# A six-block decoder in one launch: counts taken two query pairs at a time, a reordered opening, weight splits moved to VectorE, an earlier half of an output projection, a folded norm, and two differently split feed-forwards

### Which function is being tuned?

```python
def L0_attn(x):                       # gated state space, then a LayerNorm and a projection
    u = sigmoid(x @ Wg.T + bg) * (x @ WB.T)
    state_t = exp(A_log) * state_(t-1) + u_t          # a scan over the tokens
    h = states @ WC.T + D * x + x
    return (layernorm(h) * gamma + beta) @ Wout.T + bout

def L0_xattn(x, ctx, indices):        # 16 heads of 16; 64 drawn keys for each query, repeats count
    q = x @ W_q.T
    c_kv = ctx @ W_kv_down.T
    kv = c_kv[indices] @ W_kv_up.T
    return (softmax(q . k / 4) @ v) @ W_out.T

def L0_ffn(x):                        # 8 attention experts, then 8 feed-forward experts
    n1 = layernorm(x) * ln1_w + ln1_b
    q, k, v = (sum over e of rw[e] * (n1 @ proj[e]) for proj in (q_proj, k_proj, v_proj))
    hs = x + sum over e of rw[e] * causal_attention(q, k, v) @ o_proj[e]
    n2 = layernorm(hs) * ln2_w + ln2_b
    return hs + sum over e of rw2[e] * gelu(n2 @ w1[e]) @ w2[e]

def L1_attn(x):                       # a "circuit": running products of cosines
    x1 = layernorm(x + cumprod(cos(x by head))) * gamma1 + beta1
    q = cumprod(cos(x1[..., :16]))
    return layernorm(x1 + relu(q @ w1.T + b1) @ w2.T + b2) * gamma2 + beta2

x = layernorm(x + L0_attn(x))
x = layernorm(x + L0_xattn(x, ctx, indices))
x = layernorm(x + L0_ffn(x))
x = layernorm(x + L1_attn(x))
x = layernorm(x + L1_xattn(x, ctx, ctx))              # gated linear attention over the context
x = layernorm(x + L1_ffn(x))
```

### What does the change do?

- Counting: one matmul takes two pairs of queries. Its stationary operand has the low digits of both (128 columns instead of 64), its moving operand the high digits of both (32 columns instead of 16), and of the four blocks of the result the two on the diagonal are kept. There are 128 matmuls instead of 256. hot_hi is laid out with the queries innermost, so that VectorE writes it contiguously.
- Opening: one packed load holds the gate's weights; the gate is computed on 128 partitions by 256 tokens instead of 64 by 512; the scan and what follows it come ahead of the one-hot rows, which fill the gaps; keys, values and both halves of the queries are projected before the scores begin, where before the second half and the values were projected between the first scores.
- The low parts of the attention experts' weights (wqkv) move from GpSimd, beside the attention, to VectorE at the end of the attention. All six pieces are loaded ahead, each to its own place.
- The half of the output projection that takes the first 128 features is done inside the last group of heads.
- The norm of the experts' input is taken together with the norm before it, from one set of statistics; its scale is worked out from the variance.
- The circuit's weights are split by ScalarE and VectorE between the experts instead of by GpSimd. The first half of the tokens goes through the second matrix of the circuit's feed-forward unsplit (one float32 matmul instead of three), the second half split, its low part taken by VectorE from the bank. b2 is added by a matmul, and gamma and beta of the norms are folded into the two steps of the norm.

The core of the diff (it is long; what is left out follows from these parts):

```diff
-COUNTS = (range(0, 1), range(1, CR // 2 - 1), range(CR // 2 - 1, CR // 2), range(CR // 2, CR))
+COUNTS = (range(0, 1), range(1, 4), range(4, CR))
+BOTH = 2
+HALF_TILE = PAIRS // 2 // BOTH
...
-        hot_hi = e[:, :, :].rearrange("p s q -> p (s q)").bitcast(BF16).rearrange("p (q s v) -> p q s v", s=2, v=HI)
-        hot_lo = [probs[:, :, :].rearrange("p s q -> p (s q)").bitcast(BF16).rearrange("p (v q) -> p v q", v=LO),
-                  keep["room"][:, :].bitcast(BF16).rearrange("p (v q) -> p v q", v=LO)]
+        hot_hi = e[:, :, :].rearrange("p s q -> p (s q)").bitcast(BF16).rearrange("p (v s q) -> p v s q", s=2, v=HI)
+        hot_lo = [probs[:, :, :].rearrange("p s q -> p (s q)").bitcast(BF16)
+                  .rearrange("p (b v q) -> p b v q", b=BOTH, v=LO),
+                  keep["room"][:, :].bitcast(BF16).rearrange("p (b v q) -> p b v q", b=BOTH, v=LO)]
         cntT = sb("cntT", [P, NT, T], BF16)
...
+                sp.dma_start(gate_pack[:, :], a["gate_pack"]).then_inc(gate_w_in, 16)
...
-                for n, ((high, low), _) in enumerate(w_pieces):
-                    pool.wait_ge(high_ready, n + 1)
-                    pool.tensor_tensor(low, staged[n], high.bitcast(F32), ALU.subtract).then_inc(low_ready, 1)
...
+                if slot == 4:
+                    f = plan["gate"]
+                    dve.wait_ge(f.read, f.at(n))
+                    mark(dve.tensor_scalar(gate_d, gate_e, 1.0, None, ALU.add))
+                    settle()
+                    mark(dve.reciprocal(gate_e, gate_d))
+                    f = plan["bx"]
+                    settle()
+                    dve.wait_ge(f.full, f.at(n))
+                    for half in range(2):
+                        own = slice(half * SS, (half + 1) * SS)
+                        ins = dve.tensor_tensor(gated[:, half * HT:(half + 1) * HT], f.ap[own, 0:HT], gate_e[own, :], ALU.mult)
+                    ins.then_inc(f.read, 1)
+                    dve.wait_ge(f.read, f.at(n))
+                    dve.tensor_tensor_scan(states, decay[:, 0:1].broadcast_to([SS, T]), gated, 0.0, ALU.mult, ALU.add)\
+                        .then_inc(states_ready.sem, 1)
                     for v in range(HI):
                         for s in range(2):
                             own = slice(s * KSEL, (s + 1) * KSEL)
-                            dve.tensor_scalar(hot_hi[own, :, s, v], hi_b[own, :], float(v), None, ALU.is_equal)
...
+                if slot == 7:
+                    dve.wait_ge(xd_ready.sem, xd_ready.at(n, 1))
+                    add_to(n, "y", h, h)
+                    statistics(n, pre_steps, h, var_ready)
                     output_row()
-                    yield
-                    yield from one_hot(0, range(LO // 2))
-                if slot == 7:
-                    dve.wait_ge(xd_ready.sem, xd_ready.at(n, 2))
-                    add_to(n, "y", h, h)
-                    yield
-                    statistics(n, pre_steps, h, var_ready)
-                    yield
...
+                    rest(one_hot(0, range(56, LO)))
+                    rest(one_hot(1, range(LO // 2)))
+                    chunk_low(n, 0, "q")
+                    rest(one_hot(1, range(LO // 2, LO)))
+                    chunk_low(n, 1, "q")
...
+                weights_low(range(3))
                 divide(b, NG - 1)
+                weights_low(range(3, len(w_pieces)))
+
+            def weights_low(some):
+                for n in some:
+                    (high, low), _ = w_pieces[n]
+                    dve.wait_ge(high_ready, n + 1)
+                    dve.tensor_tensor(low, staged[n], high.bitcast(F32), ALU.subtract).then_inc(low_made, 1)
...
-                        normalise(h2, x2, x2_ready, tiles)
+                        for i in tiles:
+                            ins = dve.tensor_scalar(xn[c][:, i % UN, :], h2[:, i, :], mv[:, i, 0:1], rstd[:, 1, i:i + 1],
+                                                    ALU.subtract, ALU.mult)
+                        ins.then_inc(xn_ready.sem, 1)
...
-                    for k in range(CP):
-                        q = r * CP + k
-                        ins = pe.matmul(f.ap[0:LO, k * 2 * HI:(k + 1) * 2 * HI], hot_lo[q // (PAIRS // 2)][:, :, q % (PAIRS // 2)],
-                                        hot_hi[:, q, :, :].rearrange("p s v -> p (s v)"), start=True, stop=True)
+                    tile, wide = r * CP // (PAIRS // 2), BOTH * 2 * HI
+                    pairs = hot_hi.rearrange("p v s (h b q) -> p h q b s v", b=BOTH, q=HALF_TILE)
+                    for k in range(CP // BOTH):
+                        q = r * CP // BOTH % HALF_TILE + k
+                        ins = pe.matmul(f.ap[:, k * wide:(k + 1) * wide],
+                                        hot_lo[tile][:, :, :, q].rearrange("p b v -> p (b v)"), pairs[:, tile, q],
+                                        start=True, stop=True)
                     ins.then_inc(f.full, 1)
                     yield
...
-                    second, values = chunk(n, 1), project_tokens(n, "v", cT[:, :].unsqueeze(1), [wupT[:, D:2 * D]])
                     for hd in range(HG):
                         for i in range(NT):
-                            if hd and i % 2 == 0:
-                                next(second if hd == 1 or (hd, i) == (2, 0) else values, None)
                             score(n, hd, i)
-                    rest(second)
-                    rest(values)
                 yield
...
+            def project_attended(b, i, chunks):
+
+                for c in chunks:
+                    read(b, ("aT", c))
+                    f = plan[("ao", i)] if c else opened(b, ("ao", i))
+                    ins = pe.matmul(f.ap[:, 0:D], attendedT[:, c, i * P:(i + 1) * P], woT[:, c, :], start=(c == 0),
+                                    stop=(c == DC - 1))
+                if c == DC - 1:
+                    ins.then_inc(f.full, 1)
...
+                            if n == 3 and t == 1 and g == NG - 1:
+                                read(b, ("outs", 1))
+                                rest(turn(b, "aT", attended, range(1)))
+                            if n == 2 and t == 3 and g == NG - 1:
+                                for i in range(NT - 1):
+                                    project_attended(b, i, (0,))
...
-                statistics(0, xa[0])
-                statistics(1, xa[1])
-                normalise(0, xa[0], xn[0])
-                normalise(1, xa[1], xn[1])
+                for i in range(NT):
+                    rows = xa[i // UN][:, i % UN, :]
+                    ins = dve.tensor_scalar(rows, rows, keep["mv"][:, i, 0:1], keep["rstd"][:, 0, i:i + 1],
+                                            ALU.subtract, ALU.mult)
+                dve_steps.mark(ins)
...
+                def memory_low(piece):
+
+                    dve.wait_ge(weights["high"], piece + 1)
+                    if piece == 0:
+                        middle = slice(WIDE, 2 * WIDE)
+                        dve.tensor_tensor(weights["fw1"][middle, :], weights["fw1_raw"][middle, :],
+                                          weights["fw1"][middle, :].bitcast(F32), ALU.subtract).then_inc(weights["low"], 1)
+                    else:
+                        of = slice((piece - 1) * 2, piece * 2)
+                        high, low = (x[:, of, :] for x in weights["fw2"])
+                        dve.tensor_tensor(low, weights["fw2_raw"][:, of, :], high.bitcast(F32), ALU.subtract)\
+                            .then_inc(weights["low"], 1)
 
                 beside = first_circuit()
...
-def split_memory_weights(pool, w):
-
-
-    high, low = (x[:, :, :] for x in w["fw2"])
-    middle = slice(WIDE, 2 * WIDE)
-    pool.tensor_copy(w["fw1"], w["fw1_raw"]).then_inc(w["split"], 1)
-    pool.wait_ge(w["split"], 1)
-    pool.tensor_tensor(w["fw1"][middle, :], w["fw1_raw"][middle, :], w["fw1"][middle, :].bitcast(F32),
-                       ALU.subtract).then_inc(w["split"], 1)
-    pool.wait_ge(w["split"], 2)
-    pool.tensor_copy(high, w["fw2_raw"]).then_inc(w["split"], 1)
-    pool.wait_ge(w["split"], 3)
-    pool.tensor_tensor(low, w["fw2_raw"], high.bitcast(F32), ALU.subtract).then_inc(w["split"], 1)
-
...
-            def inner_rest(u, some):
-
-                for k in some:
-                    f, n = plan[("ffn", u, k)], u * FC + k
-                    pool.wait_ge(f.read, f.at(0))
-                    pool.tensor_tensor(inner_parts[1][:, n % 4, :], inner[:, n % 4, :],
-                                       inner_parts[0][:, n % 4, :].bitcast(F32), ALU.subtract)\
-                        .then_inc(inner_low[u].sem, 1)
-
...
+            def centre(u, src, dst, gain):
+
+                for g in range(UN):
+                    ins = dve.scalar_tensor_tensor(out=dst[:, g, :], in0=src[:, g, :], scalar=mv[u][:, g, 0:1],
+                                                   in1=gain[:, :], op0=ALU.subtract, op1=ALU.mult)
+                step(ins)
+
```

(88 more changed lines are left out.)

508 lines of the change are left out of this document (252 added, 256 removed).

### What does the profiler show before the change?

One profiled execution on the slowest core, in us unless ns is written; L12 is line 12 of the kernel. 1 busy time (PEld: TensorE's weight loads), 2 busy tenths in 40 slices (PEclk: granted clock), 3 DMA queues, 4 the chain that ended last, 5 costly groups with the idle time before them and its releaser, 6 DMA issues. The chain is left out here.

```text
span 464.5 us, 5098 instructions; the slowest of 8 cores (456.4 to 464.5 us)
## 1 busy us (share of the span) xinstructions
PE 353.1 (76%) x1668; PEld 242.4 (52%) x1668; DVE 319.4 (69%) x867; ACT 143.7 (31%) x285; POOL 112.2 (24%) x118
## 2 busy tenths in 40 slices
PE   1436999898789995987399999968699481757913
PEld 0124797733333331325299995668699370724612
DVE  1999611246999998751658568867968887668472
ACT  1100122111534445441221432246226240456400
POOL 6220030000210221200314551115900172641020
PEclk9856657555555566555559999989989766775876
DMA  7500004804403011000231430183000000000000
GB/s 152 144 1 0 2 1 65 136 27 68 68 1 94 1 46 47 1 1 0 57 127 45 137 91 1 35 150 107 1 0 1 1 2 0 0 0 1 0 1 23
DMA packets 25474, 18.99 MB, mean 41 GB/s; under 512 B 7304, under 2 KB 23112, under 8 KB 25448
## 3 DMA queue, kind: packets, MB, share of 16 engines
q1 hardware_dynamic: 25448, 18.67, 18.6%
HBM read 15.13 MB, written 0.26 MB: 33 GB/s over the span
## 5 line engine op out<-in xcount | busy, mean ns | idle before, releaser
L846 DVE SCALAR_TENSOR_TENSOR probs<-e,cntT 128x512 f32<-128x512 f32 x64 | 52.5, 844 | 4.4 <-ACT e L615 4.4
L821 DVE CUSTOM_DVE_ANT_0 bank<-bank,mask 128x512 f32<-128x512 f32 x64 | 43.5, 697 | 10.1 <-PE bank L1047 10.1
L615 ACT ACTIVATE e<-bank 128x512 f32<-128x512 f32 x64 | 34.8, 597 | 30.5 <-PE bank L1060 22.1
L515 POOL TENSOR_TENSOR wqkv_low<-room,wqkv_high 128x1024 fp32r<-128x1024 f32 x6 | 14.9, 2490 | 118.3 <-ACT wqkv_high L596 118.3
L1047 PE MATMUL bank<-k_stack,q_stack 48*128 48x512 f32 x64 | 40.6, 703 | 3.8 <-DVE mx L821 3.8
L1060 PE MATMUL bank<-q_stack,k_stack 50*128 50x512 f32 x64 | 39.1, 695 | 2.5 <-ACT e L615 2.3
L1060 PEld LDWEIGHTS bank<-q_stack,k_stack 50*128 50x128 f32 x64 | 17.0, 292 | 33.3 <-issue 19.8
L1071 PE MATMUL bank<-probs,v 128*32 128x512 f32 x128 | 30.0, 1032 | 4.3 <-DVE probs L846 4.3
L1783 PE MATMUL bank<-e_w_high,wqkv_high 128*128 128x256 f32 x64 | 19.3, 302 | 13.1 <-DVE wqkv_low L1631 13.1
L1047 PEld LDWEIGHTS bank<-k_stack,q_stack 48*128 48x128 f32 x64 | 17.3, 296 | 21.0 <-issue 11.4
L1631 DVE TENSOR_TENSOR wqkv_low<-room,wqkv_high 128x512 fp32r<-128x512 f32 x16 | 17.1, 1071 | 10.5 <-ACT wqkv_high L1444 10.2
(11 more groups left out here) (366 smaller groups left out, 890.2 us busy)
## 6 DMA issues: line engine op xcount, KB each, us to landing
room<-in_L_ffn_w_dram SPq DMA_DIRECT2D x8, 512.0 KB, 4.4
k_stack<-k_hi SPq DMA_DIRECT2D x8, 128.0 KB, 4.3
q_stack<-q_hi SPq DMA_DIRECT2D x8, 128.0 KB, 5.3
room<-in_L_ffn_q_proj_dram SPq DMA_DIRECT2D x2, 512.0 KB, 5.6
room<-in_L_ffn_k_proj_dram SPq DMA_DIRECT2D x2, 512.0 KB, 5.4
room<-in_L_ffn_v_proj_dram SPq DMA_DIRECT2D x2, 512.0 KB, 4.6
e_ow<-in_L_ffn_o_proj_dram SPq DMA_DIRECT2D x1, 1024.0 KB, 7.8
e_ow<-in_L_attn_w2T_dram SPq DMA_DIRECT2D x1, 1024.0 KB
```

The lines of the kernel that those rows point to most:

```text
L515: pool.tensor_tensor(low, staged[n], high.bitcast(F32), ALU.subtract).then_inc(low_ready, 1)
L615: act.activation(e[:, k % AHEAD, :], f.ap[:, :], ACT.Exp).then_inc(f.read, 1)
L821: dve.tensor_tensor_reduce(f.ap[:, :], f.ap[:, :], mask[:, i, :], 1.0, TINY, ALU.add, ALU.max, mx[:, i, hd:hd + 1]).then_inc(f.read, 1)
L846: dve.scalar_tensor_tensor(out=probs[:, k % (2 * HG), :], in0=e[:, k % AHEAD, :], scalar=1.0, in1=cntT[:, t, :], op0=ALU.min, op1=ALU.mult ...
```

### How long did it take before?

| what | before |
|---|---|
| median of 3 runs | 469.68 us |
| the profiled execution's own time | 466.27 us |
| its span, slowest core | 464.5 us |
| cores, shortest to longest | 456.4 to 464.5 us |
| TensorE busy / weight load busy | 353.1 us (76%) / 242.4 us (52%) |
| VectorE / ScalarE / GpSimd busy | 319.4 us (69%) / 143.7 us (31%) / 112.2 us (24%) |
| granted clock of TensorE, mean of the slowest core | 0.706 |

### What was expected?

The prediction saw a chain of stages: TensorE limits counting, TensorE and VectorE share the attention, short steps end it. Terms 15 - 3 + 5 + 2 + 7 = 26 us off 469.7 gave about 443, stated as 442 us, between 427 and 458.

### Did it help?

Faster: a run takes 13.1% less time than it did.

The kernel after takes 406.9 us, the median of four runs (405.2 to 407.7), beside 467.7 us for the kernel before: a ratio of 0.869 with a 95% interval of 0.860 to 0.878. That is 60.8 us less, where 442 us with a range of 427 to 458 had been forecast. All ratios here are of fast executions alone (in others one die runs at a lower clock and the whole takes longer), and one of the four after counts as slow though its time is like the rest: without it the median is 406.1 us. The span of the profiled execution is 405.9 us (it was 464.5), the granted clock of its slowest core 0.740 (0.706). GpSimd is busy for 68.8 us instead of 112.2 us, VectorE for 293.1 instead of 319.4, TensorE for 325.5 instead of 353.1.

What follows compares the result with a forecast made beforehand.

Steps and rivals of the forecast that it cites:

- not all adds up: Opening and scores: the listed savings would not sum fully, since counting now starts after x1; 15 us taken for both together.
- The pace of the counting: Counting: 203 ns per 64-column load sets 256 matmuls, some 55 us; 128 at 300 to 340 ns take 42, 12 less.
- The high digits: Opening: VectorE's one-hot writes fall from 826 ns to perhaps 300, saving 8 us.
- The order of the opening: Opening: state space first makes x1 ready earlier and lets projections move into idle time; no separate saving listed.
- The step on the low parts of the weights: End of attention: six splits on VectorE, 12.6 us, half hidden in waits; GpSimd's 9.8 us were off the path.
- Projections out of the scores: Scores: second queries and values, about 9 us of TensorE, move to idle time; perhaps 5 of VectorE's 10.1 us wait returns.
- The end of the attention: Attention's end: early half projection gains about 3 us, splits make it 3 us net loss; folded norm gains 5 us.
- The experts: Experts: splits leave GpSimd, which had slowed VectorE; VectorE takes some 5 us of them; 2 us gained.
- The circuit's feed-forward: Circuit: GpSimd's 824 ns low parts leave the path, one half runs a third of the matmuls, gamma's 1.8 us goes; 7 us gained.

### Why was the prediction wrong, in size though not in direction?

The change made the kernel 60.8 us faster, 467.7 to 406.9 us; 26 us had been forecast, 442 us, with a range down to 427. The main cause of the outcome is the opening, and in it the counting, the largest single part: with two pairs of queries in a matmul, 128 matmuls replace 256 and the counting takes 12.1 us instead of some 29. With the single-pair matmul put back alone the kernel took 424.5 us, 17.6 us more; with the double one put alone into the kernel before it was 14 to 15 us faster, its ratio 0.969 with an interval of 0.962 to 0.975.

Four parts of the change were undone one at a time in the kernel after: the counting (17.6 us), the contiguous high digits (7.6), the rows written in the gaps of the first layer (6.2) and the weights' low parts off GpSimd (7.5). That is some 39 of the 60.8 us. The rest is read from the stages of the two traces and wasn't tried.

- **The step that failed: "not all adds up", 15 us for the opening and the scores together.** They gave 40.4 us on the slowest cores: the first score came 24.5 us earlier (90.5 to 66.0 us), though the work up to it now includes both halves of the queries, the keys and the values, and the stretch from first score to last multiply by the counts fell from 113.4 to 97.5 us. Of the 25.4 us that were missing, 11.6 are the discount itself, since the savings listed before it were 12, 8, 1.6 and 5 us, 26.6 together. The rest are terms that were too small or put at nothing: 5.6 us on the counting, 8.5 us that GpSimd had cost the attention, 6.2 us for the order of the opening, and some 2 us for the projections (all below). They come to more than the 13.8 us left over, as the second half of the queries now stands in the counting's stretch (6.3 us of projections there, 2.4 before), and savings undone one at a time can overlap. Still no discount of 11.6 us was due: the counting waits for VectorE's rows of the first half and the scores wait for the counting, and what runs beside them is shorter. So 7.6 us more of VectorE's writes made the kernel 7.6 us longer, and 17.6 us more of counting made it 17.6 us longer.
- **The pace of the counting was misread.** The prediction took the 203 ns that a weight load of 64 columns shows for the time from one matmul to the next and made 55 us of 256 matmuls (256 times 203 ns is 52). Before, 128 of them took 14.26 us, 111 ns each, since loads overlap; the row that gave the 203 ns also gave 14.3 us of busy time for its 128 loads. So 256 were some 29 us. It also expected a load of 128 columns to take 300 to 340 ns; it shows 224, and double matmuls follow each other at 90 ns. Two errors that nearly cancelled: 12 us forecast, 17.6 measured, so that this term came out near by luck. The Trainium skill, "TensorE: Matmul & The Clock Gate", section "Weight-path perf modes — Fast Weight Load (FWL) and DoubleRow", says that a stationary operand of 128 columns that isn't float32 is loaded in a fast form by itself; the 90 ns for twice the columns agree with that, but no run here separates the form of the load from the rest of the matmul.
- **The high digits: 8 us forecast, 9.7 measured on VectorE** (13.2 to 3.5 us). Written contiguously they saved 7.6 us, as the kernel with the old layout alone showed (414.5 us). The other 2 us came from a hold: one of the sixteen writes before had lasted 2.74 us against a median of 0.70, beside a GpSimd operation of 2.34 us.
- **The order of the opening was given nothing.** The prediction let the state space come first only to move projections into idle time. With all rows of the first half written ahead of the first layer, the same work in another order, the kernel took 413.1 us, 6.2 us more.
- **The step on the low parts of the weights was wrong in kind.** The prediction said that GpSimd's subtractions (9.8 us for four of the six, which take the low parts of the attention experts' weights) were off the path, and that moving all six to VectorE would cost 6 us there; only beside the experts did it say that such work had slowed VectorE. Nothing waited for their results, but while each ran (2.4 us), VectorE's multiply by the counts was held: its longest took 2.87 us against a median of 0.68. With the subtractions back on GpSimd alone the kernel took 414.4 us, 7.5 us more: the attention grew by 8.5 us (6.9 on the medians of the eight cores), and the tail, the stretch from there to the experts, shrank by only 2.2 us, since on VectorE a subtraction takes 1.22 us (2.1 us had been estimated) and mostly lies in waits for TensorE. The mean of 844 ns, far over the median, was there to be seen in the trace of before. The Trainium skill, "SBUF — State Buffer", section "SBUF: two separate sides", has this rule: a GpSimd operation and a VectorE operation exclude each other for the whole instruction when the VectorE one has two SBUF inputs and GpSimd's reads SBUF, or when the VectorE one runs in a mode that takes two ports. The trace agrees on the first case: the multiply was held to 2.86 us, and the maximum, which reads a bank, kept its 0.68 us beside the same subtraction. An operation with one SBUF input was held as well, 2.42 us beside GpSimd against 0.29 us without; its mode isn't in the trace.
- **Projections out of the scores: 5 us forecast, about 7.4 us** remain of the 15.9 us of that stretch when the 8.5 us of the hold are taken off (8.4 on the medians of the eight cores). This is a difference, not a run of its own.
- **The end of the attention: 2 us forecast** (3 lost on the subtractions with the early half of the output projection, 5 gained on the folded norm), **7.3 us measured.** With the subtractions off VectorE the tail is 20.6 us against 30.1 before, so 9.5 us are left for the early half, the folded norm and a third cause, the clock. The granted clock over this tail rose from 0.50 to 0.72: the same eight matmuls of the output projection took 3.75 us at 0.50 and 1.99 us at 1.00. TensorE's whole busy time there fell by 4.9 us. The three weren't parted.
- **The experts: 2 us forecast, 5.6 us measured** (attention experts +0.4, feed-forward experts -6.0). Before, GpSimd took the low part of one of the circuit's weights in a single operation of 5.1 us, and VectorE's own subtraction beside it lasted 4.28 us against a median of 0.69; after, the longest is 2.3 us. Sixteen such subtractions of VectorE took 17.1 us before and 12.7 after, 4.4 us less. That looks like the same hold, seen in the traces but not tried alone.
- **The circuit's feed-forward: 7 us forecast, 7.4 us measured.** The number held; the reasons weren't tried. TensorE's busy time there rose, from 22.1 to 26.6 us, though the matmuls of one half are a third in number: the 7.4 us came out of waits. Before, TensorE waited 4.4 us for GpSimd's low parts and 9.5 us for the circuit's running product, after 0 and 1.4 us. The granted clock was much the same (0.67 and 0.71).

### What carries over to other kernels?

Cut the trace at events that both orders of work share, and ask of each stretch whether another engine has anything to do in it; where engines take turns, as rows, counting and scores do here, give a saving its full size (7.6 us of writes and 17.6 us of counting each came back whole). Take the pace of a stream of small matmuls from the start of the first to the start of the last, or from busy time over count (14.3 us over 128), not from the duration of one (203 ns). Compare mean and median of each group: a mean far above the median (844 against 683 ns) means that something holds a few of them, and work on GpSimd that seems to be off the path is the first suspect. A mean taken into a forecast carries such holds with it.

### What did the runs show of the hardware?

- A matmul with 128 stationary and 32 moving bf16 columns, both strided, followed its neighbour after 90 ns; one with 64 and 16 columns after 111 ns. The wider one was the quicker; why wasn't tried, but it isn't the clock: 64 wide ones took 5.75 us at a granted clock of 0.50 and again at 1.00, and 128 narrow ones 14.23 us at 0.50 and 14.26 at 0.70.
- A VectorE write of 256 bf16 elements took 220 ns when contiguous and 700 ns when every 16th element was written. GpSimd's clearing of 4,096 bf16 elements in each partition took 3.51 us in one sweep and 17.33 us along the strides.
- The low part of 128x1024 float32 took 1.22 us on VectorE and 2.36 us on GpSimd, and on GpSimd it held VectorE's multiply as well (2.86 us instead of 0.68).
- A VectorE operation with one SBUF input (128x256 float32, a scalar added) took 2.42 us beside a GpSimd operation of 2.34 us, and 0.29 us when GpSimd was idle.
